# Two head pairs per step, and another order of the groups, in two 64-wide cross attentions

### Which function is being tuned?

```python
def _L3_xattn_ref(x, context, Wq, Wk, Wv, Wo):
    HEADS, DIM_HEAD = 16, 64
    SCALE = DIM_HEAD ** (-0.5)
    q = (x @ Wq).reshape(B, N, HEADS, DIM_HEAD)          # B 16, N 100
    k = (context @ Wk).reshape(B, M, HEADS, DIM_HEAD)    # M 361
    v = (context @ Wv).reshape(B, M, HEADS, DIM_HEAD)
    sim = jnp.einsum('bihd,bjhd->bhij', q, k) * SCALE
    attn = jax.nn.softmax(sim, axis=-1)
    out = jnp.einsum('bhij,bjhd->bihd', attn, v)
    return out.reshape(B, N, 1024) @ Wo
# the block of the second layer adds bq, bk, bv, bo, and masks sim
x = x + _L1_xattn_ref(_layernorm(x), ctx, ctx, mask, ...)
x = x + _L3_xattn_ref(_layernorm(x), ctx, ...)
```

### Which lines change?

A step of each engine now does two units. TensorE's order within a step becomes: scores of two units, values of the two units four and three before, projections ahead for two units, the output projection if a batch is complete, transposes of the units two and one before. VectorE, ScalarE and GpSimd follow. The value pieces of the next batch move from units 1 to 6 of a batch to units 2 to 7.

```diff
--- before.py
+++ after.py
@@ -1353,6 +1353,10 @@
 
             return (turn // FC * GB + GB - 1) * UNITS + turn % FC
 
+        def last_of(n):
+
+            return n // UNITS if 0 <= n < N and n % UNITS == UNITS - 1 else -1
+
         def ahead(n, queries, keys, values, context):
 
             b, r = n // UNITS, n % UNITS
@@ -1360,8 +1364,8 @@
                 queries((n + 4) // UNITS // GB, (n + 4) % UNITS)
             if 0 <= n + 3 < N:
                 keys((n + 3) // UNITS, (n + 3) % UNITS)
-            if 0 <= r - 1 < len(PIECES) and b + 1 < B:
-                values(b + 1, *PIECES[r - 1], r - 1)
+            if 0 <= r - 2 < len(PIECES) and b + 1 < B:
+                values(b + 1, *PIECES[r - 2], r - 2)
             if r == 5 and b + 2 < B:
                 context(b + 2)
 
@@ -1457,18 +1461,22 @@
             pe.wait_ge(*wq_loaded.at(1))
             pe.wait_ge(*w_lo.at(2))
             pe.wait_ge(*pad_set.at(2))
-            for n in range(-UNITS, N + 5):
-                if 0 <= n < N:
-                    scores(n)
-                if n >= 5 and (n - 5) % UNITS == UNITS - 1:
-                    k.nxt.tensor((n - 5) // UNITS, one)
-                if n >= 4 and (n - 4) % UNITS == UNITS - 1:
-                    out((n - 4) // UNITS)
-                if 0 <= n - 3 < N:
-                    heads(n - 3)
-                if 0 <= n - 2 < N:
-                    transposes(n - 2)
-                ahead(n, queries, keys, values, lambda b: None)
+            for n in range(-UNITS, N + 6, 2):
+                for i in range(2):
+                    if 0 <= n < N:
+                        scores(n + i)
+                for i in range(2):
+                    if 0 <= n - 4 < N:
+                        heads(n - 4 + i)
+                if last_of(n - 5) >= 0:
+                    k.nxt.tensor(last_of(n - 5), one)
+                for i in range(2):
+                    ahead(n + i, queries, keys, values, lambda b: None)
+                if last_of(n - 3) >= 0:
+                    out(last_of(n - 3))
+                for i in range(2):
+                    if 0 <= n - 2 < N:
+                        transposes(n - 2 + i)
 
         def scalar():
             def context(b):
@@ -1543,14 +1551,16 @@
                 act.activation(hi[:], v[i][:, 0:DC, :], ACT.Copy).then_inc(w_hi.tick(), 1)
             context(0)
             k.cur.scalar_rest()
-            for n in range(-UNITS, N + 5):
-                if 0 <= n < N:
-                    exponents(n)
-                if n >= 5 and (n - 5) % UNITS == UNITS - 1:
-                    k.nxt.scalar((n - 5) // UNITS)
-                if 0 <= n - 2 < N:
-                    transposed(n - 2)
-                ahead(n, queries, keys, values, context)
+            for n in range(-UNITS, N + 6, 2):
+                for i in range(2):
+                    if 0 <= n < N:
+                        exponents(n + i)
+                    if i == 0 and last_of(n - 5) >= 0:
+                        k.nxt.scalar(last_of(n - 5))
+                    ahead(n + i, queries, keys, values, context)
+                for i in range(2):
+                    if 0 <= n - 2 < N:
+                        transposed(n - 2 + i)
 
         def vector():
             def context(b):
@@ -1654,32 +1664,37 @@
                 dve.memset(tile[:, :, :, S2:].bitcast(F32), 0.0).then_inc(pad_set.tick(), 1)
             context(0)
             k.cur.vector_rest()
-            for n in range(-UNITS, N + 5):
-                if 0 <= n < N:
-                    maxima(n)
-                if n >= 5 and (n - 5) % UNITS == UNITS - 1:
-                    b = (n - 5) // UNITS
-                    dve.wait_ge(*one.emptied(("out", b)))
-                    k.nxt.vector(b)
-                if n >= 4 and (n - 4) % UNITS == UNITS - 1:
-                    out((n - 4) // UNITS)
-                if 0 <= n - 3 < N:
-                    heads(n - 3)
-                if 0 <= n - 2 < N:
-                    transposed(n - 2)
-                if 0 <= n - 1 < N:
-                    inverse(n - 1)
-                ahead(n, queries, keys, values, context)
+            for n in range(-UNITS, N + 6, 2):
+                for i in range(2):
+                    if 0 <= n < N:
+                        maxima(n + i)
+                for i in range(2):
+                    if 0 <= n - 4 < N:
+                        heads(n - 4 + i)
+                if last_of(n - 5) >= 0:
+                    dve.wait_ge(*one.emptied(("out", last_of(n - 5))))
+                    k.nxt.vector(last_of(n - 5))
+                for i in range(2):
+                    ahead(n + i, queries, keys, values, context)
+                for i in range(2):
+                    if 0 <= n < N:
+                        inverse(n + i)
+                if last_of(n - 3) >= 0:
+                    out(last_of(n - 3))
+                for i in range(2):
+                    if 0 <= n - 2 < N:
+                        transposed(n - 2 + i)
 
         def gpsimd():
-            for n in range(N + 4):
-                if n >= 4 and (n - 4) % UNITS == UNITS - 1:
-                    k.nxt.gpsimd((n - 4) // UNITS)
-                if n < N:
-                    p = probs[n % 4][0:T]
-                    pool.wait_ge(*inverse_done.at(n + 1))
-                    pool.tensor_tensor(p, p, small[n % 5][0:T, 3, :].unsqueeze(2).broadcast_to([T, 2, S2]),
-                                       ALU.mult).then_inc(normalised.tick(), 1)
+            for n in range(0, N + 6, 2):
+                if last_of(n - 5) >= 0:
+                    k.nxt.gpsimd(last_of(n - 5))
+                for i in range(2):
+                    if n < N:
+                        p, inv = probs[(n + i) % 4][0:T], small[(n + i) % 5][0:T, 3, :]
+                        pool.wait_ge(*inverse_done.at(n + i + 1))
+                        pool.tensor_tensor(p, p, inv.unsqueeze(2).broadcast_to([T, 2, S2]), ALU.mult
+                                           ).then_inc(normalised.tick(), 1)
 
         tensor(), sync(), scalar(), vector(), gpsimd()
 
```

### What did one profiled run look like?

The page is one execution under the profiler, slowest core; times in us unless marked ns, Lnnn a source line. Parts: engine busy times, 40 slices in busy tenths (PEclk is TensorE's granted clock), DMA queues, the critical chain, the costliest instruction groups (busy, mean ns, idle before and its releaser), DMA issues.

```text
span 4053.2 us, 61886 instructions
## 1 busy us (share of the span) xinstructions
PE 3218.6 (79%) x23302; PEld 2446.0 (60%) x23302; DVE 2147.7 (53%) x5101; ACT 1481.0 (37%) x4414; POOL 648.0 (16%) x512
## 2 busy tenths in 40 slices
PE   6995585887999998498787768826855869999996
PEld 3664473555777776255566655625843657777774
DVE  4666302664666665723566765643434755545453
ACT  1121131443444444411344444404422535555452
POOL 2332102001222322000000000030021002222231
PEclk9997697887999999788888989957877989999998
DMA  2002282001000000010000000023310010000000
GB/s 81 1 1 65 89 273 79 1 1 64 9 13 9 13 9 2 22 37 1 28 17 16 16 12 1 1 77 105 109 35 27 1 53 9 12 9 12 8 5 25
DMA packets 94133, 136.56 MB, mean 34 GB/s; under 512 B 14898, under 2 KB 72186, under 8 KB 93712
## 3 DMA queue, kind: packets, MB, share of 16 engines
q1 hardware_dynamic: 87696, 124.65, 9.7%
q0 software_dynamic: 6144, 7.96, 0.7%
HBM read 116.44 MB, written 18.02 MB: 33 GB/s over the span
## 4 chain that ended last, share of the span: by engine, by line
PE 57%; issue 15%; DVE 13%; ACT 6%; POOL 5%; DMA 2%; POOLq 1%; SPq 0%; ACTq 0%; DVEq 0%
PE bank L380 36%; PE scores L1418 3%; PE scores L1086 3%; PE bank L1444 3%; PE bank L1430 3%; PE bank L1113 3%; PE bank L1828 2%; PE bank L1101 1%; DVE keys_by_head L1136 1%; DVE o L614 1%; POOL rstd L244 1%; POOL L_expert_in L897 1%; ACT probs L1529 1%; POOL gathered L913 1%; DVE probs L1611 1%
## 5 line engine op out<-in xcount | busy, mean ns | idle before, releaser
L1681 POOL TENSOR_TENSOR probs<-probs,softmax_small 100x722 f32<-100x722 f32 x256 | 356.0, 1391 | 957.8 <-DVE softmax_small L1622 957.8
L380 PE MATMUL bank<-Wv_hi,context_hi_lo 128*128 128x512 f32 (+3 forms) x960 | 324.0, 386 | 57.2 <-DVE context_hi_lo L1558 35.4
L1125 ACT ACTIVATE probs<-scores,softmax_small 100x100 f32<-100x100 f32 (+2 forms) x720 | 240.5, 361 | 281.5 <-DVE softmax_small L1151 281.5
L380 PE MATMUL bank<-context_hi_lo,Wk_hi 128*128 128x362 f32 x1152 | 322.1, 361 | 6.7 <-DVE probsT L1977 3.7
L244 POOL TENSOR_TENSOR rstd<-rstd,minus_half 100x4 f32<-100x4 f32 x56 | 56.8, 1014 | 1472.9 <-DVE rstd L231 1472.5
L1529 ACT ACTIVATE probs<-probs,softmax_small 100x361 f32<-100x361 f32 x256 | 150.8, 591 | 290.0 <-DVE softmax_small L1611 290.0
L380 PEld LDWEIGHTS bank<-Wv_hi,context_hi_lo 128*128 128x128 f32 (+1 forms) x960 | 173.9, 185 | 103.5 <-issue 51.7
L380 PEld LDWEIGHTS bank<-context_hi_lo,Wk_hi 128*128 128x128 f32 x1152 | 194.2, 190 | 33.6 <-DVE probsT L1977 4.7
L1430 PE MATMUL bank<-ident,probs 100*128 100x100 f32 (+1 forms) x1536 | 194.0, 262 | 9.2 <-POOL probs L1681 5.0
L1444 PE MATMUL bank<-probsT,values 128*64 128x100 f32 (+1 forms) x3072 | 191.0, 259 | 12.1 <-ACT probsT L1538 10.0
L1529 ACT ACTIVATE probs<-scores,softmax_small 100x361 f32<-100x361 f32 x256 | 141.7, 560 | 141.7 <-DVE softmax_small L1616 141.7
(11 more groups left out here) (387 smaller groups left out, 7236.4 us busy)
## 6 DMA issues: line engine op xcount, KB each, us to landing
w<-in_L_ffn_W SPq DMA_DIRECT2D x32, 1024.0 KB, 6.2
contextT<-in_ctxT SPq DMA_DIRECT2D x64, 361.0 KB, 3.0
w<-in_L_ffn_moe_w SPq DMA_DIRECT2D x16, 1024.0 KB, 9.5
L_expert_in<-zero SPq DMA_DIRECT2D x8, 500.0 KB
expert_in<-L_expert_in SPq DMA_DIRECT2D x8, 500.0 KB
L_expert_out<-expert_out SPq DMA_DIRECT2D x8, 500.0 KB
L_xattn_Wq<-in_L_xattn_Wq SPq DMA_DIRECT2D x2, 1024.0 KB
L_xattn_Wo<-in_L_xattn_Wo SPq DMA_DIRECT2D x2, 1024.0 KB
```

The lines of the kernel that those rows point to most:

```text
L380: ins = pe.matmul(out, lhsT, rhs, start=(i == 0), stop=(i == len(pairs) - 1))
L1125: ins = act.activation(p[0:n, h, 0:n], S[:, h // 4, h % 4, :], ACT.Exp, bias=sm[0:n, 1, h:h + 1], scale=0.25, accum_out=sm[0:n, 2, h:h + 1])
L1681: pool.tensor_tensor(p, p, small[n % 5][0:T, 3, :].unsqueeze(2).broadcast_to([T, 2, S2]), ALU.mult).then_inc(normalised.tick(), 1)
```

### How long did it take before?

| | before |
|---|---|
| median of three runs | 4055.15 us |
| the profiled execution's own time | 4054.54 us |
| its span | 4053.2 us |
| TensorE busy, of the span | 3218.6 us (79%) |
| VectorE, ScalarE, GpSimd busy | 2147.7, 1481.0, 648.0 us |
| second layer's stage, first score matmul | 971.6 us |
| fourth layer's stage, last score matmul | 3963.6 us |
| TensorE busy from 3700 to 3900 us, clock | 196.35 us, 1.00 |
| weight loads of scores kept by issue, 975 to 1620 us | 40.9 us, 124 times |
| weight loads of values kept by issue, 975 to 1620 us | 43.8 us, 125 times |

### Faster or slower?

Run time went down by 1.7%.

The change took the kernel from a median of 4056.04 us to 3988.36 us: a ratio of 0.9833, 95% interval 0.9817 to 0.9849, or 67.7 us less. Single runs after the change lay between 3981.39 and 3998.71 us.

The account below looks back on a forecast made before the run. TensorE was taken to set the pace in both 64-wide cross attentions. From 4055 us, 51 us of saved passages came off and 11 us net of waits were added: 4015 us, range 3980 to 4048.

Parts of the forecast that it names:

- The saving: Both 64-wide cross attentions: half of 0.40 us per unit goes, 0.20 x 256 units = 51 us, by halving TensorE's passages.
- The three passages that it priced: On TensorE, per unit: about 0.17 us lost at scores, 0.13 at values, 0.1 at entry into scores; 0.40 together.
- out of the scores: Six paired score matmuls take 0.68 us until the next group, against 3 x 0.17; about 0.17 us lost per unit.
- out of the values: Twelve value matmuls take 0.66 us, against 0.53 for six paired steps at the transposes' pace; about 0.13 us lost per unit.
- into the scores: TensorE's entry into the score matmuls: 0.1 us per unit, an estimate between nothing and the other two losses.
- The waits: Transposes wait for banks in each batch's first step, while present TensorE idle time goes partly away: 11 us net added.
- The way to the other side: Banks come free late in half of 128 steps, 64 x 1.58 = 101 us, giving 4105 us; chance of slower 0.10.

Follow-up runs that it names:

- the five other kernels: The five follow-up variants of the changed kernel, in the order run: 4052.19, 4314.33 (one run), 4138.16, 4049.72 and 4035.71 us.

### Why the prediction came true, and where its sum was off

The prediction was 4015 us, 40 us less than before, and the kernel came to 3988.36 us, 67.7 us less.

**The cause.** TensorE sets the pace in both cross attentions (193.53 us busy of 200 before, 193.46 after, at a granted clock of 1.00), and it loses about 0.16 us whenever it passes between matmuls on 64 rows (the scores), on 64 columns (the values) and on the full width. Two units per step make three passages where two steps of one unit made six. Putting two of the passages back per step, with the first values almost as late as in the changed kernel, cost 40 us, and lengthened the groups of scores and values from 2.35 to 2.66 us. Making ten more per step lengthened them to 3.96 us, 0.161 us for each passage. The prediction read this rightly from three starts in a row of the timeline. The Trainium skill, in "TensorEngine Tiling (Array Packing)", section Tiling Modes, says that changing the tiling mode, and not just the tile, "drains the TensorE". The traces agree that a change costs time, 0.16 us for one passage added. A change of number format at full width does not have this price: the step from the last value projection to the next group is 0.23 us in the median, whether that is another projection in split precision or the plain output projection or transposes.

**The saving was sized at 51 us and is 61 to 64.** The three passages that it priced came out near: 0.19 us per step out of the scores (0.17 forecast), 0.14 out of the values (0.13), 0.09 into the scores (0.10). It left out a fourth place, the first key projections behind the group, 0.41 us twice before and 0.43 + 0.33 after, 0.06 us per step. That makes 61 us; added up over all matmuls of both stages it is about 64. A part of the difference is the output projection, which the new order takes from between scores and values: 3.63 us before, 3.45 after, 5 us over 30 batches.

**The waits were sized at 11 us net and cost about 7.** The place was right: in the first step of a batch, which has no value pieces, the transposes wait for a bank that ScalarE and VectorE empty late, 1.0 us in twelve of 16 batches and 14.3 us with all such waits in the masked stage (the second layer's). But as many old waits went away there: 18.0 us of idle TensorE became 14.3. In the unmasked stage (the fourth layer's) 10.7 became 21.1. Both stages together became shorter by 57.7 us, which is about 64 less 7.

**Nothing was foreseen outside the steady part.** The two profiled spans differ by a further 8.8 us: 2.2 before, 2.7 between and 3.9 behind the stretches of maxima. In the traces of the five other kernels the first stretch lasts 970.3 to 981.0 us (972.8 before, 970.6 after the change) and the second 1737.0 to 1744.5 (1741.7 and 1739.0), so those two parts are no more than the spread. The last is 83.4 to 85.6 us in all five, 85.4 after the change and 89.3 before, so about 4 us there came with all of these kernels; why was not followed. All three errors, a saving taken too small, waits taken too dear and this, went the same way.

**The way to the other side, banks that come free too late, is real, and the order is what avoids it.** The same pairs in the old order (values, transposes at once, projections last) took 4049.72 us, a ratio of 0.9978: scores and values were as short, but TensorE waited 50.2 us for the banks of the values. Its idle time in both stages was 60.4 us, where the changed kernel has 35.4, and 41 us ran at the lower level of the clock, where it has none; a part of the loss was not followed. The new order with steps of one unit took 4138.16 us, a ratio of 1.0204: one unit's scores do not cover VectorE's copy of the transposed probabilities, and TensorE sat idle for 54.0 us in the masked stage alone. Pairs alone bring 0.2%, the order alone costs 2.0%, both together bring 1.7%. The prediction treated the order as a source of waits only, and did not see that without it the saving would hardly show.

**One explanation fell short on the way.** Alternating scores and values unit by unit cost 62 us where passages explain about 40. The first values then come 0.5 us sooner after the transposes, and TensorE waited 26.7 us for the copies of the transposed probabilities instead of 11.2; 17 us at the lower level of the clock are an estimate of at most 8.5 us more. With the same number of passages and 17.6 us of such waits, the cost was 40 us.

### What carries over to other kernels?

Where TensorE sets the pace, subtract start from start at the borders between groups of different shape: time lost there counts as busy, and it is saved by doing more of one shape at a time. Grouping needs cover for the copies between dependent groups, so lay work that needs none of them (here the projections, and a second unit's scores) between a group and what consumes it; price the grouping and the order together, since each alone can come to nothing or less.

### What did the runs show of the hardware that was not expected?

A passage between array shapes has a fixed price: 0.161 us with groups of two or four matmuls, and 0.16 with groups of six or twelve. The rows show it also where no wait stands in front of the next group.

Many passages also went with a lower clock. With eleven alternations between scores and values per step the granted clock was 0.95 on average from 1300 to 1450 us, so a part of that stretch ran at the lower of the two levels (1.2 and 2.4 GHz), with TensorE shown as busy for 143.86 of 150 us; with one alternation it was 1.00 at 145.61 us. One of the falls, in that run:

```profile
1340.07 0.41 PE L1422 MATMUL scores<-kT,qT 64*100 64x362 f32 x2
1341.44 0.39 PE L1450 MATMUL bank<-probsT,values 128*64 128x100 f32 x4 [0.97 <-DVE probsT L1641]
1343.80:1350.40 6.60, 6.60 (x24) 0.50 0.00 1
```

TensorE waited 0.97 us, alternated on, and from 1343.8 to 1350.4 us the clock was 0.50 (the last line: stretch, length, TensorE's busy time, clock, DMA share and GB/s). Each of the ten falls in that run's masked stage stands behind such waits, of 0.6 to 1.0 us. Neither the waits nor the passages go with a fall by themselves in every case. The changed kernel has twelve waits of 1.0 us in its masked stage and no fall there. The pairs in the old order have the changed kernel's groups of scores and values, and waits of up to 3.8 us, and spent 41 us of the two stages at the lower level. Which of the two made the clock fall was not tested on its own.
